# Two cross-partition maxima of a graph network kernel moved from GpSimd to a TensorE diagonal inside the fourth node tile

### Which function is being tuned?

```python
def _sage_layer(h, edge_src, edge_dst, deg_inv, W_self, W_neigh, b):
    agg = jax.ops.segment_sum(h[edge_src], edge_dst, num_segments=h.shape[0])
    return h @ W_self + (agg * deg_inv[:, None]) @ W_neigh + b

deg_inv = 1.0 / jnp.maximum(segment_sum(ones, dst, N), 1.0)
h   = jax.nn.relu(_sage_layer(x, src, dst, deg_inv, W_self0, W_neigh0, b0))
out = _sage_layer(h, src, dst, deg_inv, W_self1, W_neigh1, b1)
y   = layernorm(x + out)          # over the 1024 features, eps 1e-5
```

### Which lines change?

The bias and W_self0 leave GpSimd. VectorE keeps both maxima, writes two diagonals side by side into `wide` (256 columns), and TensorE multiplies them by ones in one float32 matmul at step 6 of the fourth tile, into bank 0; VectorE reduces the two halves. ScalarE's row sums start with the last three groups of the second tile and end in the third. The third and fourth tile are written out on TensorE, and TensorE waits for `scale_ready` before the loop, which now begins with the fifth tile. GpSimd's first eight groups are added with no all-reduce ahead of them; wn1 and ws1 still use it.

```diff
+        wide = wn[:, KT, 1].bitcast(F32)[:, 0:2 * P]
-        ORDER = ["b0", "ws0", "wn1", "ws1"]
+        ORDER = ["wn1", "ws1"]
...
# GpSimd
             pool.wait_ge(A_zeroed, 1)
-            spread(0)
             adds(0)
             adds(1)
-            spread(1)
             adds(2)
             pool.wait_ge(scale_ready, 3)
...
-            spread(2)
-            spread(3)
+            spread(0)
+            spread(1)
...
# TensorE, panel, after the counts of step k
+                        if isinstance(t, int) and t == 3 and k == KT - 2:
+                            pe.wait_ge(panel_out, JT + 3)
+                            pe.wait_ge(diag_ready, 3)
+                            pe.matmul(ps[:, 0, 0:2 * P], ones[:], wide, start=True, stop=True).then_inc(
+                                diag_spread, 1)
...
             def node_tiles(lhs, w, layer):
-                for r in range(2):
-                    panel(0, r, lhs, w, layer)
-                with pe.Fori(1, IT - 1 + layer) as i:
+                for t in range(4):
+                    panel(t // 2, t % 2, lhs, w, layer)
+                pe.wait_ge(scale_ready, 3)
+                with pe.Fori(2, IT - 1 + layer) as i:
...
# ScalarE
-                        if sums and g < (3 if r else 5):
-                            row_sums(5 * r + g)
+                        if (r, g) in sums:
+                            row_sums(sums[r, g])
...
-            panels(0, 0)
-            panels(1, 0, sums=True)
+            panels(0, 0, sums={(1, 5): 0, (1, 6): 1, (1, 7): 2})
+            panels(1, 0, sums={(0, g): 3 + g for g in range(KT - 3)})
...
# VectorE
-            dve.tensor_reduce(c("maxb0"), b0c[:], AX.X, ALU.max,
-                              apply_absolute_value=True).then_inc(maxes_ready, 1)
+            link(dve.tensor_reduce(c("maxb0"), b0c[:], AX.X, ALU.max, apply_absolute_value=True))
...
             def max_ws0(g):
                 if g == 4:
                     dve.wait_ge(sums_done, JT + KT)
-                    tensor_max("ws0", KT, MC["ws0"])
+                    link(dve.tensor_reduce(c("maxws0"), mx[:, MC["ws0"]:MC["ws0"] + KT], AX.X, ALU.max))
+                    dve.tensor_scalar(wide[:, 0:P], ident[:], c("maxb0"), None, ALU.mult)
+                    dve.tensor_scalar(wide[:, P:2 * P], ident[:], c("maxws0"), None, ALU.mult).then_inc(diag_ready, 1)
                 if g == 7:
-                    scale("ws0")
+                    dve.wait_ge(diag_spread, 3)
+                    dve.tensor_reduce(c("allb0"), ps[:, 0, 0:P], AX.X, ALU.max)
+                    link(dve.tensor_reduce(c("allws0"), ps[:, 0, P:2 * P], AX.X, ALU.max))
+                    pow2("ws0", c("allws0"))
+                    link(dve.tensor_scalar(c("s_ws0"), c("r_ws0"), 8192.0, None, ALU.mult))
                     signal(scale_ready)
...
-            dve.wait_ge(max_spread, ORDER.index("b0") + 1)
```

More of the change, by code:

```diff
@@ L796, in _ @@
                 if e == 0:
-                    pe.wait_ge(diag_ready, 3)
+                    pe.wait_ge(diag_ready, 4)
                     pe.matmul(ps[:, 6, 0:P], ones[:], hdiag, start=True, stop=True).then_inc(diag_spread, 1)
@@ L893, in row_sums, with panels @@
                 act.wait_ge(sums_done, JT + k + 1)
-            def panels(i, layer, splits=None, sums=False):
+            def panels(i, layer, splits=None, sums={}):
                 for r in range(2):
@@ L1181, in scale @@
                 pow2(name, c("all" + name))
-                link(dve.tensor_scalar(c("s_" + name), c("r_" + name), 8192.0 if name == "ws0" else 4096.0, None, ALU.mult))
+                link(dve.tensor_scalar(c("s_" + name), c("r_" + name), 4096.0, None, ALU.mult))
             def signal(s):
@@ L1460, in _ @@
             s_sum(0, 5)
-            dve.wait_ge(diag_spread, 3)
+            dve.wait_ge(diag_spread, 4)
             link(dve.tensor_reduce(c("allh"), ps[:, 6, 0:P], AX.X, ALU.max))
```

### Where does the old version spend its time?

How to read it: one execution, slowest core, us unless ns; L and a number is a source line. 1 busy time by engine, 2 the same in 40 slices (tenths; PEclk the granted TensorE clock), 3 DMA queues, 4 the chain that set the end, 5 groups by cost and what they waited for, 6 DMA issues and landing times.

```text
span 663.0 us, 11051 instructions
## 1 busy us (share of the span) xinstructions
PE 622.0 (94%) x3286; PEld 323.6 (49%) x3286; DVE 479.5 (72%) x1191; ACT 291.5 (44%) x528; POOL 119.4 (18%) x201
## 2 busy tenths in 40 slices
PE   4688989998999999999999899999999999999994
PEld 3644545553566666655555434444444444444442
DVE  7787488777877777359799987665346699777743
ACT  5671824435344444405676555444242212255542
POOL 4001335633233333400000000000032323000000
PEclk9799999999999999999999979999999999999998
DMA  8705000000000000043544000000155432611111
GB/s 316 267 22 232 2 0 0 0 1 0 1 1 1 0 0 0 1 160 128 190 132 154 33 1 1 0 1 1 43 232 168 169 126 81 256 64 63 65 65 56
DMA packets 14990, 50.33 MB, mean 76 GB/s; under 512 B 2488, under 2 KB 2648, under 8 KB 14944
## 3 DMA queue, kind: packets, MB, share of 16 engines
q1 hardware_dynamic: 14944, 49.77, 21.0%
HBM read 40.45 MB, written 9.31 MB: 75 GB/s over the span
## 4 chain that ended last, share of the span: by engine, by line
PE 70%; DVE 15%; issue 5%; DMA 4%; ACT 3%; SPq 1%; POOL 0%; POOLq 0%; ACTq 0%; DVEq 0%
PE ps L789 25%; PE ps L692 15%; PE ps L826 13%; PE ps L665 11%; PE ps L589 5%; DMA ws<-in_L_gnn_W_neigh 3%; DVE xz L1400 2%; DVE scratch L1351 2%; DVE wn L315 1%; DVE hmx L1344 1%; DVE scratch L1358 1%; SPq L389 1%; DMA ws<-in_L_gnn_W_self 1%; DVE table L1424 1%; PE ps L745 1%
## 5 line engine op out<-in xcount | busy, mean ns | idle before, releaser
L789 PE MATMUL ps<-xz,wn 128*128 128x512 f16 x600 | 134.3, 384 | 4.9 <-DVE wn L1408 4.5
L665 PE MATMUL ps<-wn,xz 128*128 128x512 f16 x480 | 115.0, 378 | 2.8 <-DVE wn L315 1.4
L692 PE MATMUL ps<-xz,ws 128*128 128x420 f16 (+1 forms) x576 | 116.1, 339 | 0.0
L854 ACT ACTIVATE scratch<-ps 128x240 uint16<-128x240 f32 x160 | 58.8, 370 | 119.5 <-PE ps L589 101.1
L1164 DVE TENSOR_SCALAR lohot<-iota_lo,table 125x128 f16<-125x128 f16 x320 | 87.8, 274 | 25.2 <-PE ps L589 24.6
L1166 DVE TENSOR_SCALAR scratch<-iota_q,table 125x240 f16<-125x240 f16 x320 | 103.9, 325 | 0.3 <-issue 0.2
L505 POOL TENSOR_TENSOR A<-A,scratch 128x120 int32 x160 | 72.6, 454 | 138.2 <-ACT scratch L854 108.9
L789 PEld LDWEIGHTS ps<-xz,wn 128*128 128x128 f16 x600 | 59.0, 99 | 77.5 <-issue 7.6
L731 PE MATMUL ps<-A,zh 128*128 128x420 f16 (+1 forms) x480 | 84.7, 340 | 0.0
L826 PE MATMUL ps<-wn,A 128*128 128x512 f16 x200 | 75.8, 379 | 0.0
L826 PE MATMUL ps<-ws,A 128*128 128x512 f16 x200 | 75.8, 379 | 0.0
(11 more groups left out here) (185 smaller groups left out, 657.8 us busy)
## 6 DMA issues: line engine op xcount, KB each, us to landing
ws<-in_L_gnn_W_neigh SPq DMA_DIRECT2D x16, 512.0 KB, 4.4
zh<-in_x SPq DMA_DIRECT2D x9, 512.0 KB, 8.5
scratch<-in_x SPq DMA_DIRECT2D x9, 512.0 KB, 3.2
ws<-in_L_gnn_W_neigh SPq DMA_DIRECT2D x4, 1024.0 KB, 17.0
ws<-in_L_gnn_W_self SPq DMA_DIRECT2D x4, 1024.0 KB, 8.8
ws<-in_L_gnn_W_self SPq DMA_DIRECT2D x8, 512.0 KB, 3.7
wn<-in_L_gnn_W_self SPq DMA_DIRECT2D x8, 512.0 KB, 4.7
partial<-scratch SPq DMA_DIRECT2D x8, 512.0 KB, 2.8
```

What stands on the lines that cost most here:

```text
L665: ins = pe.matmul(ps[0:TP, 2 * r + half, :], lhs(a, k, t), w[:, k, b, half * HD:(half + 1) * HD], start=(k == 0 and a == 0 and b == 0), st ...
L692: ins = pe.matmul(ps[:, b, 0:CH[n]], ws[:, k, a, bass.ds(f * P, P)], xT[h][:, k, CO[n]:CO[n] + CH[n]], start=(k == 0 and a == 0 and h == 0 ...
L789: ins = pe.matmul(ps[:, b, :], slot[:, k, a, :], Tm[m][:, k, w, :], start=(m in (1, 2, 5) and k == 0 and a == 0 and w == 0), stop=(k == HK ...
L854: act.activation(stage[0:TP, r], ps[0:TP, 8 - banks + r % banks, 0:HN].rearrange("p (j w) -> p j w", j=JT), ACT.Copy).then_inc(counts_copi ...
```

### How fast was the old version?

| | |
|---|---|
| median of 3 runs | 666.46 us (664.19 to 667.35) |
| the profiled execution | 664.71 us, its span 663.0 us |
| PE busy | 622.0 us, 94% of the span |
| DVE, ACT, POOL busy | 479.5, 291.5, 119.4 us |

### What was predicted before the run?

TensorE carries 70% of the chain of waits; its pauses behind GpSimd's exchanges of code were to go. The terms gave -3.9 us: 660.8 from the profiled run, 662.6 from the median, middle 661.7 us; range 658.4 to 664.6.

### Did it help?

The edit saved 0.53% of the run time.

The changed kernel takes 662.26 us, median of 7 runs (660.32 to 663.57), against 665.72 (664.19 to 667.35) for the kernel before on the same chip: a ratio of 0.9947, interval 0.9928 to 0.9967, so 3.5 us less. The forecast was 661.7, faster by just over 0.5%. The profiled execution took 660.35 us with a span of 658.7, against 664.71 and 663.0.

A forecast was written before the change was run, and what follows sets the result against it.

The forecast's parts named there:

- The bound and the cause: TensorE carries 70% of the chain; GpSimd's exchange of code behind each all-reduce, 7.1 us, delays its adds and so TensorE.
- both pauses: TensorE waits for ScalarE ahead of the counts at 65.03 and 91.82 us, 2.13 and 2.56 us; all 4.69 us go.
- rival (1): One exchange stays ahead of GpSimd's first add, so only TensorE's later pause goes: -1.8 us, 662.9 us; chance 0.09.
- The sum: TensorE up to the fifth tile: -2.13 - 2.56 + 0.6 + 0.2 = -3.9 us, bounds -4.3 to -3.4.
- the matmul: Float32 with 256 columns on TensorE in the fourth tile: adds 0.6 us, between 0.35 and 0.70, without waiting.
- the hold behind the diagonal: TensorE stands for `scale_ready` after its fourth tile: 0.2 us, bounds 0 to 0.6.
- The moves costed at nothing: ScalarE's row sums from about 60 us, covered by TensorE's third tile, and VectorE's lost wait for the bias: nothing.
- The exchange left behind the last add: GpSimd's change to the all-reduce's code before wn1, even at 32.6 us, ends within 38.10 us of rest: nothing.
- (2), the hold: Behind the diagonal VectorE's chain costs more, or written-out tiles reach TensorE late: 1 to 2 us; chance 0.09.
- (3): TensorE's late pause of 4.47 us meets another clock; if the fall is missed, 658.2 us, faster; chance 0.05.
- (4): Row sums wait for W_self0 in the second tile; landing at 71.5 us makes it 0.5% slower, 668; chance 0.05.
- Two signs: Of being right: no GpSimd pause over a microsecond before 280 us. Of being wrong: ScalarE waiting for DMA at 60.

### Why was the prediction right, by its steps?

**The bound and the cause.** Right. GpSimd's exchange of code, not the all-reduce's 0.4 us, made both pauses: an all-reduce of a constant brings one of them back at either place (2.32 and 2.35 us), the first although it had ended some 32 us before the adds could begin, and an operation that draws the code in sooner takes the first away without moving the spread at all. That the line of `ident` shares the adds' code, on which the first pause hung, was right too: the first add has no "issue" ahead of it and no exchange of its own, so rival (1) falls. The run with the first all-reduce put back shows what it would have cost, 2.4 us.

The Trainium skill, "GPSIMD Engine Reference", section "Instruction dispatch", says that the first call after a load of code pays about 6 us that no instruction in the profile shows. For the way to the all-reduce's code the rows agree (5.54 and 5.86 us; 6.5 the first time, from 18.4 to 24.9 in the run with the first all-reduce put back); the way back took 6.8 to 7.2, and 9.8 and 10.3 where it was drawn ahead of the first counts. By the Trainium skill, "GPSIMD Engine Reference", section "Engine selection", GpSimd is where a reduction over partitions belongs. Here the spread on TensorE cost 0.44 us, and on GpSimd two exchanges between adds.

**The sum.** Forecast -3.9 us for the stage, measured -4.06. By its terms: the two pauses went (-4.69, as forecast); the matmul took 0.44 us where I took 0.6; the hold behind the diagonal was 0.36, where I took 0.2 out of 0 to 0.6. These four make -3.89. The remaining 0.17 is a term that the prediction hadn't: a pause costs more than its row says. A product's row shows 0.38 us while the next starts 0.22 later, so the tail of the last product before a pause is shown as busy. Without the pauses that their rows show and without the matmul, the stage is 36.63 us in the kernel before (two pauses), 36.46 in the changed one and in that with the early exchange (one), and 36.28 with both pauses gone: about 0.17 for each pause.

The 0.6 was scaled from a row that I misread. In the 0.35 us behind 387.87 the granted clock was 0.63, so part of them ran at the lower level. In the changed kernel the same diagonal of 128 columns runs at 1.00, and the next product starts 0.22 us behind it:

```profile
381.81 0.39 PE L803 MATMUL ps<-lohot,ones 128*128 128x128 f32 x2
382.03 7.93 PE L794 MATMUL ps<-xz,wn 128*128 128x512 f16 x36
```

Twice the columns cost twice the time, 0.44: columns do make up the whole, as the upper bound had it, and it is the row that was too dear. That matmul and hold together come out as forecast (0.80) is luck, since both were off by 0.16, one each way. So is some of the agreement of the whole: the pause of 1.45 us at 559 is in no term of the sum.

**The moves costed at nothing.** Right here, for the cover that the text named: ScalarE's wait for the DMA (0.63 us against the half microsecond expected) and the eight sums lie beside TensorE's third tile. But the text didn't say that the cover was itself a part of the change. With both all-reduces left in, the same move costs 3 us of pause. The exchange left behind the last add was costed right too: it had 38.09 us of rest ahead of the all-reduce of wn1.

**The rivals.** (2), the hold, came with 0.36 us and not 1 to 2. Its other half, that written-out tiles come late to TensorE, did not happen in the panels; something of its kind came 470 us later, where the prediction didn't look: 1.45 us behind a jump, which goes when the instructions are moved. (3) came in part: in the profiled execution the long late pause was 0.5 us shorter and the 12 matmuls behind it 0.8 us faster. It isn't to be credited to the change: in the runs above these matmuls took 4.07 to 5.28 us, and the two with the diagonal at step 4 and the instructions moved are at 5.28 again. (4) did not come. Two signs were drawn wrong: GpSimd's timeline does have pauses of more than a microsecond before 280 (up to 2.12, for ScalarE's counts), and ScalarE did wait for the DMA at 60, which I had counted as a sign against me though I expected half a microsecond of it; neither cost TensorE anything.

**What stays open.** Why TensorE pauses at 559 us isn't settled. It depends on where the instructions lie, and the DMA view of the changed kernel from 555 to 562 us has a transfer of instructions in it:

```profile
q8 instruction: 1, 0.02, 0.8%
```

It lies 0.5 us behind the first product of the last part. In the run with the instructions moved there is such a packet too, 0.6 us behind that product (at 557.4, the product at 556.80), and TensorE doesn't pause there. So the transfer alone doesn't make the pause.

The Trainium skill, "Advanced Engine Details and Errata", section "ISA Cache", gives the cache line of instructions as 16 KB, or 256 instructions. The size of that one packet agrees; no run shows that TensorE waited for it.

Open too is why the clock falls behind some pauses of 2 to 3 us and not behind others, and the pause of 0.93 us that is left in the tenth tile wasn't tried.

### What carries over to other kernels?

A short GpSimd instruction of another kind between two of the usual ones can cost two exchanges of code: look for "issue" ahead of the next instruction, not at the duration of the odd one. Either move the odd one to another engine or draw the exchange into time in which that engine has nothing to do; here one dummy operation gave 2.6 us of the stage, and the whole change 4.1. And a move that is free beside one edit may cost 3 us of pause without it, so a change made of parts is to be costed as a whole, and its parts each for itself.

### What the hardware did that I had not expected

The exchange back to the adds' code took 7.1 us with the DMA quiet (from 83.8), and also from 57.0, where the DMA moved some 400 GB/s for the first 2 us; it took 9.8 and 10.3 where it was issued at 52.9 and 50.8 and the DMA moved that much for most of it. No run changed the DMA alone, so that this is the reason is only likely. The granted clock fell to its lower level behind pauses of 2.32, 2.35, 4.35, 5.17 and 5.26 us, which made the tile behind it 1.7 to 1.9 us longer each time, and not behind 2.13 and 2.56 in the kernel before or 2.36 and 3.09 with the tiles written out. And a program written out longer near its start can make TensorE pause by 0.9 to 2.0 us some 470 us later, and 16 matmuls that never run are enough to take that away.
